# First norm, convolution, gates and first triangular inverse of the next sequence moved into the stages of the current one

## What was changed

Each of the first seven sequences now carries work of the next one. The experts hold its first norm (x0 to a buffer of its own, xn0) and convolution tiles 0 to 11, in banks 4 and 5, so that the experts keep two pairs of banks instead of three. The matmul of the gates follows the experts, and the gates themselves stand on ACT and DVE ahead of the scores of attention A. Convolution tiles 12 to 15, the silus (four tiles at a time, in place) and decays and L of chunks 0 to 3 stand ahead of the scores of attention B, in place of ten dummy matmuls. The substitutions of chunks 0 to 3 and the inverse of chunk 0 come in B's loop and tail. After the tail come the fronts of chunks 0 and 1; L and front of chunks 4 and 5 move into the loop at chunk 0, the fronts of chunks 2 and 3 into it at chunk 1. Buffers are laid out anew for it. The first sequence's part runs by itself at the start, and the last sequence carries nothing.

```diff
--- before.py
+++ after.py
-LN_BANK = (6, 0, 0, 0)
+LN_BANK = 0
+FRONT_AT = (0, 1, 4, 5, 2, 3, 6, 7)
+IN_FFN = (1, 3, 6, 8, 11, 13)
...
+        def conv_out(t):
+
+            return KT[:, t, :] if t < 4 else QT[:, t - 4, :] if t < 8 else VT[:, t - 8, :]
+
+        def conv_bank(t):
+
+            return ps[4 + t % 2] if t < 12 else ps[t % 2]
 
...
+            def first_mean(b):
+                pe.wait_ge(x_in_s.sem, x_in_s.at(b, 16))
+                pe.matmul(ps[4][:, :], w("mean"), x0[:, :], start=True, stop=True).then_inc(l0_pe.sem, 1)
+
+            def first_variance(b):
+                pe.wait_ge(l0_act.sem, l0_act.at(b, 1))
+                for t in range(4):
+                    mm = pe.matmul(ps[5][:, t:t + 1], sq[:, 128 * t:128 * t + 128], w("mean", 0, 1),
+                                   start=True, stop=True)
+                mm.then_inc(l0_pe.sem, 1)
+
+            def first_scale(b):
+                pe.wait_ge(l0_dve.sem, l0_dve.at(b, 2))
+                for t in range(4):
+                    mm = pe.matmul(ps[5][:, 128 * t:128 * t + 128], sd[:, 0, t:t + 1].broadcast_to([128, 128]),
+                                   w("ident"), start=True, stop=True)
+                mm.then_inc(l0_pe.sem, 1)
+
...
             def gates_in(b):
-                pe.wait_ge(ln_dve.sem, ln_dve.at(b, 3))
-                pe.matmul(ps[6][0:48, :], w("wab"), xn[:, :], start=True, stop=True).then_inc(ab_mm.sem, 1)
-
-            def qkv(b, t):
-                if t >= 4:
-
-                    pe.wait_ge(taps.sem, taps.at(b, 6 * ((t - 4) // 2) + 5 + t % 2))
-                pe.matmul(ps[t % 4][:, :], w("wqkv", 128 * ORDER[t], 128 * ORDER[t] + 128), xn[:, :],
-                          start=True, stop=True).then_inc(qkv_mm.sem, 1)
+                pe.wait_ge(l0_dve.sem, l0_dve.at(b, 3))
+                pe.matmul(ps[6][0:48, :], w("wab"), xn0[:, :], start=True, stop=True).then_inc(ab_mm.sem, 1)
+
+            def qkv_pair(b, t):
+                if t >= 2:
+                    pe.wait_ge(taps.sem, taps.at(b, 3 * t))
+                else:
+                    pe.wait_ge(l0_dve.sem, l0_dve.at(b, 3))
+                for t1 in (t, t + 1):
+                    pe.matmul(conv_bank(t1), w("wqkv", 128 * ORDER[t1], 128 * ORDER[t1] + 128), xn0[:, :],
+                              start=True, stop=True).then_inc(qkv_mm.sem, 1)
+
...
+            def first_keys(b):
+
+                pe.wait_ge(conv.sem, conv.at(b, 1))
+                pe.wait_ge(tc_ok.sem, tc_ok.at(b, 1))
+                for c in range(4):
+                    keys(b * NC + c, c, CD, c)
+
...
-                for t in range(4, NT):
-                    qkv(b, t)
-                    if t == 5:
-
-                        pe.wait_ge(g_dve.sem, g_dve.at(b, 17))
...
-                    if c == 2:
+                    if c in (0, 2):
                         pe.wait_ge(st_ok.sem, st_ok.at(n, 1))
-                        keys(n + 4, c + 4, CD)
+                        keys(n + 4, c + 4, CD, 0)
                         front(n + 4, c + 4, CD)
+                    if c == 1:
+                        pe.wait_ge(st_ok.sem, st_ok.at(n, 1))
+                        front(n + 1, 2, CD)
...
                 def fc1(j):
-                    k = j % 3
-                    if j >= 3:
-                        pe.wait_ge(f_act.sem, f_act.at(b, j - 2))
-                        pe.wait_ge(f_dve.sem, f_dve.at(b, j - 2))
+                    k = j % 2
+                    if j >= 2:
+                        pe.wait_ge(f_act.sem, f_act.at(b, j - 1))
+                        pe.wait_ge(f_dve.sem, f_dve.at(b, j - 1))
...
+                if follow:
+                    first_mean(b + 1)
                 fc1(0)
+                if follow:
+                    first_variance(b + 1)
                 fc1(1)
+                if follow:
+                    first_scale(b + 1)
+                    qkv_pair(b + 1, 0)
+                fc2(0)
...
+                    if follow and j - 3 in IN_FFN[:5]:
+                        qkv_pair(b + 1, 2 * IN_FFN.index(j - 3) + 2)
                 fc2(NE - 2)
                 fc2(NE - 1)
+                if follow:
+                    gates_in(b + 1)
                 keep_warm(1)
...
+                if follow:
+                    pe.wait_ge(g_dve.sem, g_dve.at(b + 1, 5))
...
+                if follow:
+                    pe.wait_ge(b_xn.sem, b_xn.at(b, 2))
+                    qkv_pair(b + 1, 12)
...
-                keep_warm(10)
+                if follow:
+                    first_keys(b + 1)
+                    qkv_pair(b + 1, 14)
+                    pe.wait_ge(l_ok.sem, l_ok.at(b * NC + NC + 3, 1))
...
-                    if i == 11:
-                        pe.wait_ge(x_in_s.sem, x_in_s.at(b + 1, 16))
-                        mean(b + 1, 0)
-                    if i == 15:
-                        pe.wait_ge(b_row.sem, b_row.at(b, 2))
-                        variance(b + 1, 0)
-                    if i == 17:
-                        spread_scale(b + 1, 0)
-                    if i == 20:
-                        gates_in(b + 1)
                 pv(30)
                 pv(31)
-                for t in range(4):
-                    qkv(b + 1, t)
+                if follow:
+                    start_inverse(n0 + NC, 0)
+                    x_level(n0 + NC, 0, 0)
+                    tz_level(n0 + NC, 0, 0)
+                    x_level(n0 + NC, 0, 1)
                 pe.wait_ge(b_at.sem, b_at.at(b, 2))
                 for e in range(NX):
...
+                if follow:
+                    tz_level(n0 + NC, 0, 1)
+                    x_level(n0 + NC, 0, 2)
+                    tz_level(n0 + NC, 0, 2)
...
+            def first_taps(b, t):
+                for t1 in (t, t + 1):
+                    sc.wait_ge(qkv_mm.sem, qkv_mm.at(b, t1 + 1))
+                    sc.activation(conv_out(t1), conv_bank(t1), ACT.Identity,
+                                  scale=w("convw", KSZ * ORDER[t1] + 3, KSZ * ORDER[t1] + 4)).then_inc(tap0.sem, 1)
+
+            def conv_silu(b, i):
+                sc.wait_ge(taps.sem, taps.at(b, 12 * i + 12))
+                four = (KT, QT, VT[:, 0:4, :], VT[:, 4:8, :])[i]
+                sc.activation(four, four, ACT.Silu).then_inc(conv.sem, 1)
+
...
+                    if follow and j == 1:
+                        first_taps(b + 1, 0)
+                    if follow and j - 3 in IN_FFN[:5]:
+                        first_taps(b + 1, 2 * IN_FFN.index(j - 3) + 2)
...
+                if follow:
+                    gates(b + 1)
...
+                if follow:
+                    conv_silu(b + 1, 0)
+                    first_taps(b + 1, 12)
+                    conv_silu(b + 1, 1)
+                    conv_silu(b + 1, 2)
+                    first_taps(b + 1, 14)
+                    conv_silu(b + 1, 3)
...
+                if follow:
+                    first_inverse(n0 + NC)
...
+            def first_keys(b):
+
+                n0 = b * NC
+                ve.wait_ge(eg_in0.sem, eg_in0.at(b, 64))
+                ve.wait_ge(kk_mm.sem, kk_mm.at(n0 + 3, 1))
+                for c in range(4):
+                    decays(n0 + c, c)
+                    keys(n0 + c, c, CD, c)
+
...
+                if follow:
+                    conv_pair(b + 1, 0)
                 for j in range(2, NE):
                     hidden(j)
+                    if follow and j in IN_FFN:
+                        conv_pair(b + 1, 2 * IN_FFN.index(j))
...
+                if follow:
+                    gates_split(b + 1)
+                    gates_softplus(b + 1)
+                    gates_decay(b + 1)
...
+                if follow:
+                    conv_pair(b + 1, 12)
+                    first_keys(b + 1)
+                    conv_pair(b + 1, 14)
...
-                layer_norm(b + 1, 0)
+                if follow:
+                    for k in range(2):
+                        substitute(b + 1, k)
                 heads_out(0)
-                gates_split(b + 1)
-                gates_softplus(b + 1)
+                if follow:
+                    level(n0 + NC, 0, CD)
                 heads_out(1)
-                conv_pair(b + 1, 0)
+                if follow:
+                    level(n0 + NC, 1, CD)
                 ve.wait_ge(b_wo.sem, b_wo.at(b, 1))
                 ve.wait_ge(fin.sem, fin.at(b, 1))
                 ve.tensor_tensor(x[:, :], x[:, :], ps[4][:, :], ALU.add).then_inc(fin.sem, 1)
                 ve.wait_ge(fin.sem, fin.at(b, 2))
                 xe = x[:, :].rearrange("a (e t) -> a e t", e=NX)
                 ve.tensor_tensor(xe, xe, obm[:, :].unsqueeze(2).broadcast_to([128, NX, 128]), ALU.add).then_inc(fin.sem, 1)
-                gates_decay(b + 1)
+                if follow:
+                    level(n0 + NC, 2, CD)
```

More of the change, by code:

```diff
@@ L164, in build @@
         prod = sb("prod", [128, 2, BASE - 1, BASE - 1])
-        slot[0] = 6
-        ybuf = [take(1) for _ in range(4)]
         slot[0] = 18
```

(230 more changed lines are left out.)

398 lines of the change are left out of this document (154 added, 244 removed).

## What the kernel has to compute

```python
x = x + gated_delta_net(_layernorm(x))     # L0_attn: W_qkv, causal depthwise conv of 4 taps, silu,
                                           # 16 value heads of 64; scan over the tokens:
#   S = S * exp(g_t);  kv = S k_t;  delta = (v_t - kv) * beta_t;  S = S + k_t delta^T;  o_t = S q_t
#   g = -exp(A_log) * softplus(a + dt_bias);  beta = sigmoid(x W_b)
#   then o * silu(x W_z), an RMS norm for each head, and W_out
x = x + moe(_layernorm(x))                 # L0_ffn: 15 experts (top 3) and a shared one, GEGLU
x = x + attention16(_layernorm(x))         # L1_attn: 16 heads of 8, softmax over the query axis
x = x + nested_attention(_layernorm(x))    # L1_ffn: 8 heads of 16, a norm of its own inside
```

## The kernel as it stood

| | |
|---|---|
| time, median of 3 runs | 3871.13 us (3871.07 to 3879.93) |
| profiled execution: its own time, its span | 3907.32 us, 3905.5 us |
| busy share of the span | PE 76%, PE weight loads 40%, DVE 51%, ACT 37%, POOL 19% |
| granted clock of PE, mean | 0.86 |
| chain that ended last | PE 52%, DVE 24%, DMA 12%, issue 5%, ACT 2%, SP 2%, POOL 2% |

### Profiler output for the unedited kernel

How to read it: one execution, slowest core, us unless ns; L and a number is a source line. 1 busy time by engine, 2 the same in 40 slices (tenths; PEclk the granted TensorE clock), 3 DMA queues, 4 the chain that set the end, 5 groups by cost and what they waited for, 6 DMA issues and landing times.

```text
span 3905.5 us, 91889 instructions
## 1 busy us (share of the span) xinstructions
PE 2951.9 (76%) x40000; PEld 1578.4 (40%) x40000; DVE 1975.3 (51%) x3543; ACT 1440.1 (37%) x3142; POOL 745.2 (19%) x828
## 2 busy tenths in 40 slices
PE   3777867778687786887868878678786787867877
PEld 2652236522374233741337413464134641346413
DVE  6533675336743458434484354733547435574356
ACT  3332343333443334434244252342423425334253
POOL 1212112121131201212013110221102212022120
PEclk8898888988789887998879988799887998869987
DMA  4111121111211112111121111301113011130111
GB/s 121 26 45 27 28 54 27 45 25 27 55 26 45 26 27 61 20 45 26 26 61 20 45 27 25 68 14 44 27 26 69 14 44 28 25 70 13 53 16 27
DMA packets 218530, 146.12 MB, mean 37 GB/s; under 512 B 160264, under 2 KB 205320, under 8 KB 212752
## 3 DMA queue, kind: packets, MB, share of 16 engines
q1 hardware_dynamic: 197776, 121.36, 13.0%
q10 hardware_dynamic: 20352, 18.88, 3.5%
HBM read 105.50 MB, written 34.66 MB: 36 GB/s over the span
## 4 chain that ended last, share of the span: by engine, by line
PE 52%; DVE 24%; DMA 12%; issue 5%; ACT 2%; SPq 2%; POOL 2%; DVEq 0%; POOLq 0%; ACTq 0%
PE bank L812 6%; PE bank L567 5%; PE bank L869 4%; DVE arenaB L1202 4%; DMA parts_scratch<-arenaB 4%; DMA arenaA<-parts_scratch 3%; PE bank L800 3%; PE bank L586 3%; PE bank L761 3%; PE bank L752 2%; DMA l_scratch<-arenaB 2%; PE bank L582 2%; PE bank L753 2%; PE bank L465 2%; PE bank L849 2%
## 5 line engine op out<-in xcount | busy, mean ns | idle before, releaser
L1445 DVE TENSOR_REDUCE arenaB<-bank 128x2 f32<-128x1024 f32 x256 | 311.9, 1221 | 291.9 <-PE bank L800 291.9
L1068 ACT ACTIVATE arenaB<-bank,arenaB 128x512 f32<-128x512 f32 x512 | 346.7, 683 | 172.9 <-DVE arenaB L1445 166.4
L1264 DVE TENSOR_TENSOR arenaB<-bank,W 128x256 f32<-128x256 f32 x384 | 161.5, 423 | 325.1 <-PE bank L567 319.5
L567 PE MATMUL bank<-arenaB 64*64 64x64 f32 x6144 | 253.4, 237 | 86.3 <-DVE arenaA L1280 52.4
L800 PE MATMUL bank<-arenaB 48*128 48x512 bf16 x512 | 175.8, 428 | 174.8 <-POOL arenaB L1608 174.8
L812 PE MATMUL bank<-arenaB 128*1 128x512 f32 x1024 | 276.0, 633 | 28.8 <-DVE arenaB L1450 28.8
L465 PE MATMUL bank<-W 128*128 128x512 f32 x580 | 288.8, 639 | 0.0
L869 PE MATMUL bank<-arenaB,arenaA 128*128 128x512 f32 x512 | 269.8, 611 | 12.1 <-ACT arenaB L1086 12.1
L586 PE MATMUL bank<-arenaB 64*64 64x64 f32 x6144 | 256.8, 235 | 23.1 <-issue 14.4
L567 PEld LDWEIGHTS bank<-arenaB 64*64 64x64 f32 x6144 | 226.3, 150 | 105.1 <-DVE arenaA L1280 59.0
L1602 POOL TENSOR_TENSOR arenaB<-arenaB,arenaA 128x512 f32<-128x512 f32 x120 | 150.8, 1262 | 591.8 <-DMA arenaA<-comb_scratch 444.4
(11 more groups left out here) (206 smaller groups left out, 5551.6 us busy)
## 6 DMA issues: line engine op xcount, KB each, us to landing
arenaA<-comb_scratch SPq DMA_DIRECT2D x24, 1280.0 KB, 9.1
arenaB<-gamma_scratch SPq DMA_DIRECT2D x16, 1024.0 KB, 9.5
l_scratch<-arenaB SPq DMA_DIRECT2D x32, 512.0 KB, 2.7
arenaA<-eg_scratch SPq DMA_DIRECT2D x16, 768.0 KB, 9.4
arenaA<-parts_scratch SPq DMA_DIRECT2D x96, 128.0 KB, 5.0
arenaA<-parts_scratch ACTq DMA_DIRECT2D x96, 128.0 KB, 5.4
A<-l_scratch SPq DMA_DIRECT2D x512, 4.0 KB, 1.8
arenaB<-x_scratch SPq DMA_DIRECT2D x512, 4.0 KB
```

What stands on the lines that cost most here:

```text
L567: mm = pe.matmul(cell(AB, res_half(e, g), q), L[c][s, q, :], T[s, q, :], start=True, stop=True)
L1068: ex = sc.activation(Ering[i % 8], ps[PAIR_BANK[p % 3] + t][:, :], ACT.Exp, bias=mcol[:, i % 8:i % 8 + 1], scale=-1.0, accum_out=zcol[:, i ...
L1264: ve.tensor_tensor(Wm[:, 4 * g:4 * g + 4, :], group(AB, g).rearrange("a (q t) -> a q t", q=4), mask, ALU.mult).then_inc(w_ev.sem, 1)
L1445: ve.tensor_reduce(mcol[:, 2 * (p % 4):2 * (p % 4) + 2], both(bank), AX, ALU.min).then_inc(a_m.sem, 1)
```

## On the chip

Change in run time: +4.7%.

The kernel after takes 4058.1 us (median of 4 runs, 4054.98 to 4071.13) against 3875.53 us before (3871.07 to 3890.29): a ratio of 1.047 (95% interval 1.043 to 1.051), 183 us slower. 145 us faster was forecast. The profiled execution after has a span of 4054.2 us, 148.7 us above that of before; the stage times that follow are from these two executions, and add up to 148.7 us and not to 183.

What follows compares the result with a forecast made beforehand. VectorE was taken to set the pace at the handover, PE in the experts. 60 - 16 - 8 - 12 - 4 = 20 us per handover, 140 us over seven, net about 145 us with first and last sequence: 3725 us, range 3610 to 3830.

Steps and rivals of the forecast that it cites:

- 4 us for the fronts that move into it: Chunk loop: the fronts of chunks 2 to 5 move into it and cost 4 us for each handover.
- a path of 25 us: Handover: division and product, three levels of the first inverse, two fronts and first solve remain; the stretch gives back about 57 us.
- 3 us less in the attention's loop: Second attention: the first norm and the gates leave its loop, which saves 3 us more.
- 8 us were forecast for the first attention: First attention's lead-in: the gates end about 8 us after its 40 us are over.
- 12 us for the second: Second attention's 30 us lead-in: the last taps, four scans and four L products add about 12 us.
- 16 us forecast: Experts, bound by PE: twelve more tiles at 0.86 us add 10 us, and stalls 6 us.
- stalls at 6 us: Experts: taps, four us per pair of tiles, stand before the hidden products with only two pairs of banks; 6 us.
- 20 us forecast: Start of the kernel: the first sequence's front now runs unmixed, some 20 us longer.
- forecast 25 us shorter: Last sequence: it drops its idle work on an absent follower, some 25 us.

## Review

### Why the prediction was wrong

**The direction was wrong because of the chunk loop, and this is the main cause of the outcome: the change also put the 8x8 substitutions of chunks 4 to 7 one chunk later in DVE's program, so that PE waits for their block inverses twice in every sequence.** The cut diff does not show this move. The prediction's only term for the loop was 4 us for the fronts that move into it, and the late substitutions had no term in its sum: they were put at nothing without a reason. This is the step that failed. The 4 us themselves were near: with the two substitutions put back to the end of chunks 1 and 3, and everything else of the change kept, the loop took 115.6 us, 2.5 us more than before. With the substitutions late it took 28 us more in each of the first seven sequences (113.1 to 141.0 us) and 31 us in the last, about 225 us in all, more than the whole loss (183 us by the medians, 148.7 us between the two profiled spans). Putting them back brought the kernel from 4.7% slower than before to 1.0% faster (3866.21 against 3897.26 us). Delaying them in the old kernel alone lengthened its loop to 135.1 us and the kernel from 3897.26 to 4071.23 us.

What counts is the place of the substitution and not its busy time: both runs move it without changing its work. With the substitutions put back DVE is busy for 52.66 us in the loop of sequence 2, 7.4 us more than before, and the loop grew by 2.5 us. A substitution of 3.3 us is a link of a chain (store and 16 loads of L's blocks, substitution, store, 16 loads, start of the inverse) whose last member PE wants at a fixed place. In the trace after, the substitution's data had been issued at 1190.4 us, it began at 1213.4 us, and PE then stood still from 1213.5 to 1225.2 us. The prediction did not follow this chain.

The Trainium skill, "DMA: Bandwidth & Descriptors", "Rules for kernel authors", advises to issue a DMA early, compute, and wait for it late. The runs agree: with the same store and loads issued 7 us instead of 26 us behind their input, 16 waits of about 11 us went out of the kernel.

**The second attention's tail and the handover were right.** The forecast left a path of 25 us from the last division of the second attention to the next state update, 57 us less than before, and 3 us less in the attention's loop. The path took 26 us. Measured were 53.9 us from the last update of x to the next state update, 6.9 us in the scores of attention B, and about 1 us in the tail.

**Both lead-ins were right in size, in part by luck.** 8 us were forecast for the first attention, where the gates end late, and 12 us for the second, for the last taps, scans and L products; they grew by 8.2 and 11.9 us. In the trace after, the gates do end the first lead-in, and the second ends with DVE's taps, scans and L products, without a gap from 1558 to 1574 us, where the transfers used to end it. But the sum has no term for what stands ahead of this work: DVE idles until ACT brings the first piece of it, and ACT first issues the attention's loads (L336), which wait for a store.

```profile
1439.92 6.24 ACTq L336 DMA_DIRECT2D arenaA<-parts_scratch  x6
1446.19 1.28 ACT L1021 ACT_TABLE_LOAD   x1 [17.62 <-DMA parts_scratch<-arenaB]
1448.18 0.42 DVE L1258 TENSOR_SCALAR arenaB<-arenaB 16x512 f32<-16x512 f32 x1 [13.28 <-ACT arenaB L1021]
...
1558.08 4.03 DVE L1310 SCALAR_TENSOR_TENSOR arenaA<-bank,W,arenaA 128x511 f32<-128x511 f32 x6 [9.26 <-ACT arenaA L1044]
```

That is 13.28 us of idle time where the lead-in grew by 8.2 us, and 9.26 us where it grew by 11.9 us. How much of it another order on ACT would give back was not tested.

**The experts were mis-sized: 16 us forecast, 26 us measured.** The twelve tiles were priced at 10 us of PE, and stalls at 6 us. The tap operations alone are worth 8.5 us (with DVE's taps cut to 8 columns each the stage took 81.7 instead of 90.2 us), and two pairs of banks instead of three with the new order 4.1 us (the last sequence, which carries no tiles, went from 63.6 to 67.7 us). So the stalls are 12.6 us and not 6. The other 14 us are a remainder that no run isolates; with the short taps PE spends 12.61 us on the tiles and 3.11 us on the first norm, which the prediction left out of this stage. One conv pair in the timeline of PE (fc1 is L816 and L817, fc2 L825, the tiles of the convolution L561), after:

```profile
1364.45 1.02 PE L817 MATMUL bank<-xn,W 128*128 128x512 f32 x2
1365.31 1.02 PE L825 MATMUL bank<-arenaB,W 128*128 128x512 f32 x2
1368.69 1.10 PE L816 MATMUL bank<-xn,W 128*128 128x512 f32 x2 [2.36 <-DVE arenaB L1524]
1369.62 1.66 PE L817 MATMUL bank<-xn,W 128*128 128x512 f32 x2
1371.08 1.91 PE L825 MATMUL bank<-arenaB,W 128*128 128x512 f32 x2
```

The next expert's matmul needs a pair of banks that a hidden product on DVE must free, and that product stands behind six taps of 4.23 us: PE idles 2.36 us. The matmuls after the wait then take 1.7 to 1.9 us instead of 1.0 us, at half the clock (last section).

**The start of the kernel was mis-sized: 20 us forecast, 50 us measured** (133.4 to 183.9 us to the first state update). The chain of waits there, after, shows why; it was read, not tested by a run.

```profile
83.13 3.64 PE bank L561 x4
86.78 0.70 ACT arenaA L1044
87.51 3.38 DVE arenaA L1310 x5
90.93 3.79 PE bank L561 x4
```

With two banks for the convolution, tiles, first tap and DVE taps follow each other, 7.8 us a pair, where four banks took turns before; and the L stores, the block loads and the block inverses of chunk 0 come behind the whole convolution, from 122 us on, which is the one wait of 36 us that is left.

**The last sequence was forecast 25 us shorter, for its idle work on an absent follower.** Without the late substitutions it became 4.9 us shorter (406.5 to 401.6 us). Its second attention, where part of that work stood, gave back 10 us from the first row minimum to the last update of x, and its lead-ins about 3 us; its chunk loop and its experts took about 4 us more each, which the forecast did not count.

Put together for the kernel with the substitutions put back: 49 us more at the start, 12.1 us less in each of seven sequences (sum of the stages, 480.3 to 468.2 us) and 4.9 us less in the last give 40 us less; the spans differ by 41.6 us (3905.5 to 3863.9 us). So the late substitutions explain the direction, but not all of the miss: without them the kernel took 3866.21 us, above the forecast range that ends at 3830. What is missing of the forecast 145 us is the experts (11 us more than forecast, seven times), the start (29 us) and the last sequence (20 us), some 127 us together, of which the other stages gave some 24 us back.

### What to carry to other kernels

When work is moved, write down for each moved producer the chain to its last consumer, transfers included, and the place in the consumer's program where it is wanted; a short operation with 9 us of store and loads behind it must stand right where its input lands, even if its engine is far from full. A stage whose busy share is low still has no room at a point where another engine waits for the next product of that engine. And the first and last of a row of overlapped sequences pay or save by other rules than those in the middle: price them by their own chains.

### What the hardware showed that was not expected

- A wait of PE of only 2.36 us was followed by half the clock. In the experts of the kernel after, a wait of 3.04 us on PE, a stretch behind it, a stretch behind the wait of 2.36 us that ended at 1368.69 us, and the one after that (granted clock is the third number from the end of a stretch):

```profile
1360.91 1.12 PE L825 MATMUL bank<-arenaB,W 128*128 128x512 f32 x2 [3.04 <-POOL arenaB L1745]
```

```profile
1362.00:1366.00 4.00, 4.00 (x11) 1.58 (x9) 2.24 (x4) 1.87 (x3) 0.08 (x1) 1.00 0.60 253
...
1370.00:1373.00 3.00, 3.00 (x5) 1.21 (x4) 0.75 (x1) 0.69 (x1) 1.24 (x2) 0.50 0.00 0
1374.50:1380.00 5.50, 5.50 (x14) 2.29 (x14) 4.82 (x8) 2.34 (x4) 0.21 (x1) 1.00 0.00 0
```

  PE was at full clock before the wait of 2.36 us and is busy throughout after it, at 0.50, and then at 1.00 again; pairs of matmuls took 1.71 us in between instead of 0.86 us in the chain of waits. The length of the wait does not decide it: in the first seven sequences PE waits 2.36 us ahead of such a matmul 20 times, 14 times the clock fell behind it and six times it did not, and the longer wait of 3.04 us left it at 1.00. The Trainium skill, "TensorE: Matmul & The Clock Gate", "Part 1", says that a gate passes half or all of the clock by how busy the engine has been; the trace has just these two levels, 1.2 and 2.4 GHz.
- Sixteen loads of 4 KB each take SP between 5.8 and 10.5 us just to issue. For the loads of L's blocks (9.2 to 10.5 us) this is more than the 1.7 us from issue to landing of one: the issuing, not the transfer, sets the length of that stretch of the chain.
